# Remainders from GpSimd to VectorE, gathers in a row, and long operations between the steps of a recurrence

## The chip, the cores and the metric

The kernel runs on one core of a Trainium2 chip. The metric is the device time of one execution in microseconds (us); the median of several executions counts. TensorE is called PE in the profile, VectorE DVE, ScalarE ACT, GpSimd POOL and SyncE SP.

## What is computed

Two layers on x of 4 x 512 x 256. The first adds linear attention and a mixture of 16 experts of 176 units (6 chosen per token). The second adds a recurrent layer of 512 hidden units and a mixture of 8 experts (2 chosen) with a shared expert. The core of the second:

```python
x = x + attention(xn) + mixture0(xn)
xn = _layernorm(x)
u = einsum('bsd,hd->bsh', xn, W_in) + b_in
def step(state, u_t):
    s = jnp.tanh(u_t + state * gamma + beta)
    return (s, s)
states = scan(step, zeros, u over the 512 positions)
y = einsum('bsh,dh->bsd', states, W_out) + b_out
routed = sum over the 2 chosen experts of cw * (silu(xn @ wg.T) * (xn @ wu.T)) @ wd.T
shared = (silu(xn @ sg.T) * (xn @ su.T)) @ sd.T
x = x + y + routed + shared
```

## The kernel before, in words

The 512 positions are cut into 4 blocks j of 128 positions; a block has 4 x 128 = 512 tokens. Products are made in fp16 with weights and activations split into a head and a remainder, three matmuls for one (`split_product`, L709). Making a head is a ScalarE copy to fp16, making a remainder a subtraction.

Four dense phases (`run_phase`, L445) compute the first layer, until about 474 us. Then follow 36 units u = 0 to 35 (`UNITS`, L79), numbered n = DENSE0 + u in the code. Units 0 to 2 (S) are thirds of the shared expert for block 0. Units 3 to 26 (R) handle a pair of tiles of 128 sorted tokens each, with the weights of the expert that the tile belongs to. Units 27 to 35 (S) are the shared expert for blocks 1, 2 and 3. Each engine runs its own hand-written program over the units, in order, and waits on semaphores.

**The recurrence** runs beside it. A step is one scan instruction on VectorE (`step`, L1724, which writes zbuf) and one tanh on ScalarE (L1287, which writes RING); each waits for the other. Six steps belong to a unit (`unit_step`, L1297 and L1795), and the other work of these engines stands before, between and after the steps of its unit. The last steps are in unit 33.

**TensorE** in a unit n: first what `UNIT_FRONT` puts at its front (norm_turn, logits, inputs, rank, attend), then the gate and up products of n, with the turning of the pair before (`h_turn`), then the down products of n - 2 (`downs`, L1086). Down products need the remainder hl of their unit.

**The S units' hidden values.** ScalarE makes silu (L1250), VectorE multiplies (`gated`, L1735), ScalarE makes the head hh (`h_head`, L1259), GpSimd makes the remainder hl (`h_tail`, L1871). `gated(n)` waits for the remainder of n - 2, whose buffer it overwrites.

**UNIT_FRONT** (L413) lists what stands at the front of a unit, ahead of its first step. Each engine does its part of an entry: `split_states(j, c)` is ScalarE's head of a quarter of block j's states (L1202) and VectorE's remainder of it (L1637), both needed by `attend(j)` on TensorE (L811), which multiplies the states by W_out; `inputs` is TensorE's product of u and ScalarE's copy of it into RING (L1186); `exp` is ScalarE's exponential for routing; `rows` is ScalarE's copy of xn as fp16 (L1184) and GpSimd's two remainders (L1903). `shared_add` (L1650) adds a block's shared result on VectorE.

**Gathers and combines.** After the tile pairs of a group of two blocks are stored (`store_tiles`, L1938), GpSimd fetches each token's two expert rows by indirect DMA (`gather`, L1917), 32 instructions in all, and VectorE adds them (`combine`, L1664). `GATHERS` and `COMBINES` (L437) say in which unit. The second half, 16 to 31, is for blocks 2 and 3. A block is stored by SyncE (L688) when its combines and additions are done.

## Time and profile before

| | |
|---|---|
| median of 3 executions | 677.58 us (676.92 to 679.07) |
| profiled execution, own time | 680.39 us |
| its span, first to last instruction | 678.8 us |
| PE busy | 624.3 us, 92% |
| DVE busy | 448.0 us, 66% |
| ACT busy | 369.1 us, 54% |
| POOL busy | 247.4 us, 36% |
| mean granted PE clock | 0.977 |
| gathers (W<-yrows), issue to landing | 2.9 us, median of 32 |

Times in the trace count from the start of the span. "Busy" of PE means that matmuls are in the array, at whatever clock. In a timeline a row is: start, duration, engine, line, operation, output<-input, shape, number of merged instructions, and in brackets the idle time before it and what ended it. Starts of units on TensorE in this trace: unit 1 at 476.1, 4 at 490.4, 6 at 504.3, 10 at 537.3, 20 at 581.9, 27 at 622.7, 33 at 648.5, 35 at 658.5.

### The profile page before, as it was taken

The page shows a single profiled execution, that of the slowest core. Times are in us where ns is not written, and L with a number is a line of the kernel's source. Part 1 is how long each engine was busy: PE and PEld are TensorE (multiplying, and loading weights), DVE is VectorE, ACT ScalarE, POOL GpSimd, SP SyncE. Part 2 cuts the span into 40 slices and gives each one's busy share as a digit, 9 for nine tenths or more (in the row PEclk, how much of TensorE's full clock was granted, in tenths as well). Part 3 has the DMA queues.
Part 4 walks back from the last instruction along what each step waited for, and adds up shares of the span by engine and source line. Part 5 has one row for each costly group of instructions (what it writes and reads, how often), then busy time and mean ns, then how long its engine had stood idle before and what let it go on. Part 6 is the DMA issues. An engine that isn't in the chain of part 4 may idle for free. (4 is left out here: it accounts for less than half of the span.)

```text
span 678.8 us, 12642 instructions
## 1 busy us (share of the span) xinstructions
PE 624.3 (92%) x3607; PEld 343.8 (51%) x3607; DVE 448.0 (66%) x1519; ACT 369.1 (54%) x1008; POOL 247.4 (36%) x267
## 2 busy tenths in 40 slices
PE   6999899999999988999999989999877899888985
PEld 2665344544444434444454434454554576656754
DVE  7873876567943767674677775567682756774666
ACT  2445445456446456567556666746456647563550
POOL 5246222222242125532225523223610342653483
PEclk8999999999999999999999999999987899988998
DMA  8103577773495435852556620507322455752133
GB/s 305 60 1 132 188 247 242 246 233 95 141 341 188 153 104 173 267 185 96 177 187 209 218 93 1 214 11 123 87 38 63 93 143 129 174 153 77 40 113 99
DMA packets 91228, 99.06 MB, mean 146 GB/s; under 512 B 30478, under 2 KB 81774, under 8 KB 90734
## 3 DMA queue, kind: packets, MB, share of 16 engines
q10 hardware_dynamic: 45840, 46.40, 20.9%
q1 hardware_dynamic: 39950, 37.21, 19.0%
q0 software_dynamic: 5376, 14.69, 7.2%
q8 instruction: 30, 0.49, 0.3%
q14 instruction: 32, 0.26, 0.1%
HBM read 27.96 MB, written 64.03 MB: 136 GB/s over the span
## 5 line engine op out<-in xcount | busy, mean ns | idle before, releaser
L1876 POOL TENSOR_TENSOR hl<-scr,hh 128x512 f16<-128x512 f32 (+2 forms) x100 | 115.9, 1159 | 288.7 <-ACT hh L1265 287.1
L1295 ACT ACTIVATE RING<-zbuf 128x16 f32<-128x16 f32 x512 | 111.0, 217 | 149.6 <-DVE zbuf L1732 145.3
L714 PE MATMUL G<-xT,W 128*128 128x512 f16 (+2 forms) x600 | 146.3, 380 | 4.9 <-ACT scr L1257 2.9
L714 PE MATMUL U<-xT,W 128*128 128x512 f16 (+2 forms) x600 | 147.2, 382 | 2.7 <-DVE scr L1747 2.7
L1732 DVE TENSOR_TENSOR_SCAN zbuf<-C,RING 128x32 f32<-128x32 f32 x350 | 77.0, 220 | 76.1 <-ACT RING L1295 75.7
L714 PE MATMUL Y<-hh,W 128*128 128x512 f16 x352 | 119.3, 380 | 6.7 <-POOL hl L1876 6.6
L714 PEld LDWEIGHTS U<-xT,W 128*128 128x128 f16 (+3 forms) x600 | 61.4, 103 | 72.4 <-DVE scr L1747 4.0
L714 PEld LDWEIGHTS G<-xT,W 128*128 128x128 f16 (+3 forms) x600 | 60.1, 102 | 69.7 <-issue 5.1
L1753 DVE TENSOR_TENSOR U<-U,CS 128x512 f32<-128x512 f32 x88 | 60.4, 686 | 39.2 <-PE U L714 32.7
L1257 ACT ACTIVATE scr<-G 128x512 f32<-128x512 f32 (+2 forms) x100 | 58.8, 588 | 47.1 <-PE G L714 46.6
L1265 ACT ACTIVATE hh<-scr 128x512 f16<-128x512 f32 (+2 forms) x100 | 61.8, 618 | 28.8 <-DVE scr L1747 26.1
L1747 DVE TENSOR_TENSOR scr<-scr,U 128x512 f32<-128x512 f32 (+2 forms) x100 | 67.3, 673 | 8.6 <-POOL hl L1876 4.7
L714 PE MATMUL Y<-hl,W 128*128 128x512 f16 x176 | 66.8, 379 | 0.0
L714 PEld LDWEIGHTS Y<-hh,W 128*128 128x128 f16 (+1 forms) x352 | 34.4, 98 | 54.1 <-POOL hl L1876 10.7
L1732 DVE TENSOR_TENSOR_SCAN zbuf<-gam,RING 128x32 f32<-128x32 f32 x162 | 38.8, 240 | 23.6 <-ACT RING L1295 23.1
L1945 POOL DMA_DIRECT2D yrows<-scr x48 | 26.8, 559 | 69.6 <-issue 69.0
L1079 PE MATMUL Y<-W,hh 88*128 x192 | 33.8, 279 | 9.7 <-DVE hl L1766 9.7
L714 PE MATMUL Y<-xT,W 128*128 128x512 f16 x144 | 35.3, 397 | 1.0 <-DVE gexp L1437 1.0
L1912 POOL DMA_INDIRECT xrows<-XR,row_id x32 | 33.0, 1031 | 8.0 <-issue 8.0
L1926 POOL DMA_INDIRECT W<-yrows,row_id x32 | 31.9, 998 | 8.9 <-issue 6.7
L1042 PE MATMUL U<-W,BD 128*128 x144 | 26.9, 325 | 5.8 <-DVE scr L1760 3.6
L1042 PE MATMUL U<-W,CS 128*128 x144 | 27.9, 333 | 4.1 <-DVE scr L1760 3.5
(195 smaller groups left out, 849.9 us busy)
## 6 DMA issues: line engine op xcount, KB each, us to landing
xrows<-zeros ACTq DMA_DIRECT2D x15, 1280.0 KB, 6.1
yrows<-zeros ACTq DMA_DIRECT2D x12, 1536.0 KB, 6.0
stage<-weights SPq DMA_DIRECT2D x20, 384.0 KB
yrows<-scr POOLq DMA_DIRECT2D x48, 128.0 KB
yrows<-zeros ACTq DMA_DIRECT2D x3, 1408.0 KB, 5.6
stage<-weights SPq DMA_DIRECT2D x14, 256.0 KB
parked<-RING SPq DMA_DIRECT2D x1, 3520.0 KB, 12.7
W<-parked SPq DMA_DIRECT2D x1, 3520.0 KB, 11.6
```

Source lines behind the costliest of these rows:

```text
L714: last = nc.tensor.matmul(bank_, w(wp), act(ap), start=start and n == 0, stop=stop and n == count - 1)
L1042: last = nc.tensor.matmul(U[t][:, 0:2 * FE], XG[r % RING_XG][:, t, xp * KD + kd, :], w[:, :, :, at:at + FE].rearrange("p o g n -> p (o g) n"),
L1079: last = nc.tensor.matmul(bank_[:, t * DIM:(t + 1) * DIM], act[ap][0:HF, a, at:at + P], routed_down[0:HF, half, wp, DS(experts[n][t], 1), ...
L1257: nc.scalar.activation(sg[a][rows, :], G[rows, :], ACT.Silu, scale=1.0 / W_SCALE).then_inc(silu_done, 1)
L1265: nc.scalar.activation(hh[rows, a, :], h32[a][rows, :], ACT.Copy).then_inc(hhead_done, 1)
L1295: nc.scalar.activation(RING[:, (t + 1) % RING_T, ::2], zbuf[:, 1::2], ACT.Tanh).then_inc(state_done, 1)
L1732: nc.vector.tensor_tensor_scan(zbuf[:, :], held_gamma if held else gam[:, :], RING[:, t % RING_T, :], 0.0, ALU.mult, ALU.add)\
L1747: nc.vector.tensor_tensor(h32[a][rows, :], sg[a][rows, :], U[a][rows, :], ALU.mult).then_inc(gated_done, 1)
L1753: nc.vector.tensor_tensor(U[a][:, :], U[a][:, :], spread_slot(phase), ALU.mult).then_inc(weighed_done, 1)
L1876: nc.gpsimd.tensor_tensor(hl[rows, a, :], h32[a][rows, :], hh[rows, a, :], ALU.subtract)\
L1912: nc.gpsimd.indirect_dma_start(xrows, bass.IndirectOffsetOnAxis(row_id[:, j, b, k:k + 1], 0), XR[:, b, :], None).then_inc(scattered, 16)
L1926: nc.gpsimd.indirect_dma_start(YG[:, i % RING_YG, :], None, yrows, bass.IndirectOffsetOnAxis(row_id[:, j, b, k:k + 1], 0))\
```

## The change

Four things, all in the units.

1. The remainders of units 27 to 35 (from `LATE` on) are made by VectorE (`late_tail_of`), that of n - 1 after step 4 of unit n; they count on a semaphore of their own, `late_tail`, and `tail_through` sends TensorE and `gated` to it. GpSimd makes no remainder after unit 2.
2. Gathers 16 to 31 are issued in a row by GpSimd at unit 30, instead of three per unit from 30 to 35.
3. Combines: 4 at the end of each of units 32, 33 and 34 (3 at 32 and 33 before), 4 after the last unit (10 before). The addition of block 2's shared result moves from after the last unit to the front of unit 35, on VectorE ahead of its last two halves of `split_states`.
4. `UNIT_GAPS` puts long operations behind a step of a unit, instead of at a unit's front: ScalarE's and VectorE's halves of `split_states` behind steps 3 and 5, and in other units than before (block 1: units 1 to 4 instead of 6 to 9; block 2: 20 to 23 instead of 21 to 24), the copies of the inputs one by one behind steps 0 and 2 of units 7 and 8, `exp` behind step 4 of unit 6 (front of 7 before), `rows` behind steps 3 and 5 of unit 5.

```diff
+        late_tail = sem("late_tail")
...
-            5: [("shared_add", (0, Y[0])), ("norm_turn", (7, Y[1])), ("rows", (3, 0))],
-            6: [("logits", (7, Y[1][1])), ("rows", (3, 1)), ("split_states", (1, 0))],
-            7: [("inputs", (3, 0, Y[1])), ("exp", (7,)), ("split_states", (1, 1))],
-            8: [("inputs", (3, 2, Y[1])), ("split_states", (1, 2))],
-            9: [("rank", (3, Y[1][1])), ("split_states", (1, 3))],
+            5: [("shared_add", (0, Y[0])), ("norm_turn", (7, Y[1]))],
+            6: [("logits", (7, Y[1][1]))],
+            7: [("inputs", (3, 0, Y[1]))],
+            8: [("inputs", (3, 2, Y[1]))],
+            9: [("rank", (3, Y[1][1]))],
...
-            21: [("split_states", (2, 0))],
...
-            35: [("split_states", (3, 2)), ("split_states", (3, 3))],
+            35: [("shared_add", (2, Y[0])), ("split_states", (3, 2)), ("split_states", (3, 3))],
...
-        GATHERS = {**{18 + n: (2 * n, 2 * n + 2) for n in range(8)}, 30: (16, 19), 31: (19, 22), 32: (22, 25),
-                   33: (25, 28), 34: (28, 31), 35: (31, 32)}
-        COMBINES = {**{19 + n: (2 * n, 2 * n + 2) for n in range(8)}, 32: (16, 19), 33: (19, 22)}
-        COMBINED_BEFORE = (0, 16, 22)
+        GATHERS = {**{18 + n: (2 * n, 2 * n + 2) for n in range(8)}, 30: (16, 32)}
+        COMBINES = {**{19 + n: (2 * n, 2 * n + 2) for n in range(8)}, 32: (16, 20), 33: (20, 24), 34: (24, 28)}
+        UNIT_GAPS = {(5, 3): ("rows", (3, 0)), (5, 5): ("rows", (3, 1)),
+                     (7, 0): ("input_copy", (3, 0, Y[1][0])), (7, 2): ("input_copy", (3, 1, Y[1][1])), (6, 4): ("exp", (7,)),
+                     (8, 0): ("input_copy", (3, 2, Y[1][0])), (8, 2): ("input_copy", (3, 3, Y[1][1])),
+                     **{(1 + c, 3): ("states_head", (1, c)) for c in range(KH)},
+                     **{(1 + c, 5): ("states_tail", (1, c)) for c in range(KH)},
+                     **{(20 + c, 3): ("states_head", (2, c)) for c in range(KH)},
+                     **{(20 + c, 5): ("states_tail", (2, c)) for c in range(KH)}}
+        COMBINED_BEFORE = (0, 16, 28)
...
+        LATE = DENSE0 + 27
...
+            if n >= LATE:
+                return late_tail, dense_units(n + 1) - dense_units(LATE)
...
             def unit_step(u, i):
                 step(TICKS0, SLOTTED * u + i)
+                unit_gap(u, i, gaps)
...
+            def late_tail_of(n):
+                a, rows = n % 2, slice(0, rows_of(n))
+                dve.wait_ge(hhead_done, dense_units(n + 1))
+                nc.vector.tensor_tensor(hl[rows, a, :], h32[a][rows, :], hh[rows, a, :], ALU.subtract).then_inc(late_tail, 1)
...
                 unit_step(4)
+                if n > LATE:
+                    late_tail_of(n - 1)
...
-            shared_add(2, Y[0])
+            late_tail_of(DENSE0 + len(UNITS) - 1)
...
-                if kind(n - 1) != "R":
+                if kind(n - 1) != "R" and n <= LATE:
                     h_tail(n - 1, (n - 1) % 2)
```

How the order changes, at three places. In these rows a scan stands as SCALAR_TENSOR_TENSOR, and the lines of the changed kernel are its own.

VectorE from unit 34 to the end, before. SH is a half of `split_states`, scr<-scr,U is `gated`, xres<-Y `shared_add`, xres<-W a combine:

```order
L1634 SCALAR_TENSOR_TENSOR SH<-RING,SH 128x16
L1637 SCALAR_TENSOR_TENSOR SH<-RING,SH 128x4x127 x2
L1747 TENSOR_TENSOR scr<-scr,U 120x512
L1637 SCALAR_TENSOR_TENSOR SH<-RING,SH 128x4x127 x2
L1747 TENSOR_TENSOR scr<-scr,U 112x512
L1660 SCALAR_TENSOR_TENSOR xres<-Y,xres 128x512 x2
L1672 SCALAR_TENSOR_TENSOR xres<-W,share_of,xres 128x256 x10
L1660 SCALAR_TENSOR_TENSOR xres<-Y,xres 128x512 x2
```

and now (hl is a remainder):

```order
L1655 SCALAR_TENSOR_TENSOR SH<-RING,SH 128x16
L1658 SCALAR_TENSOR_TENSOR SH<-RING,SH 128x4x127 x2
L1768 TENSOR_TENSOR scr<-scr,U 120x512
L1779 TENSOR_TENSOR hl<-scr,hh 120x512
L1693 SCALAR_TENSOR_TENSOR xres<-W,share_of,xres 128x256 x4
L1681 SCALAR_TENSOR_TENSOR xres<-Y,xres 128x512 x2
L1658 SCALAR_TENSOR_TENSOR SH<-RING,SH 128x4x127 x2
L1768 TENSOR_TENSOR scr<-scr,U 112x512
L1779 TENSOR_TENSOR hl<-scr,hh 120x512
L1779 TENSOR_TENSOR hl<-scr,hh 112x512
L1693 SCALAR_TENSOR_TENSOR xres<-W,share_of,xres 128x256 x4
L1681 SCALAR_TENSOR_TENSOR xres<-Y,xres 128x512 x2
```

A remainder, four combines and the addition of block 2 now stand ahead of the last two halves of `split_states`.

GpSimd from unit 32's remainder of unit 31 to the end, before:

```order
L1876 TENSOR_TENSOR hl<-scr,hh 120x512
L1926 DMA W<-yrows,row_id 128x256 x3
L1876 TENSOR_TENSOR hl<-scr,hh 112x512
L1926 DMA W<-yrows,row_id 128x256 x3
L1876 TENSOR_TENSOR hl<-scr,hh 120x512
L1926 DMA W<-yrows,row_id 128x256 x3
L1876 TENSOR_TENSOR hl<-scr,hh 120x512
L1926 DMA W<-yrows,row_id 128x256
L1876 TENSOR_TENSOR hl<-scr,hh 112x512
```

and now, from the last store of a tile on:

```order
L1973 TENSOR_LOAD tile_row
L1973 ISA x2
L1974 ISA
L1974 DMA yrows<-scr 128x256
L1955 DMA W<-yrows,row_id 128x256 x16
```

Nothing stands between the gathers any more.

ScalarE in units 6 and 7, before, from the last two steps of unit 6 on (RING<-zbuf is a step's tanh, scr<-U a tile's silu, scr<-Y the copy of a result, hh<-C a head):

```order
L1295 ACTIVATE RING<-zbuf 128x16 x2
L1193 ACTIVATE RING<-Y,ubias 128x4x128 x2
L1153 ACT_TABLE_LOAD
L1153 ACTIVATE gexp<-gexp 128x4x8
L1202 ACTIVATE SH<-RING 128x4x127
L1295 ACTIVATE RING<-zbuf 128x16
L1285 ACTIVATE scr<-Y 128x512
L1295 ACTIVATE RING<-zbuf 128x16
L1271 ACT_TABLE_LOAD
L1271 ACTIVATE scr<-U 128x176
```

and now, from step 4 of unit 6 on:

```order
L1314 ACTIVATE RING<-zbuf 128x16
L1168 ACT_TABLE_LOAD
L1168 ACTIVATE gexp<-gexp 128x4x8
L1314 ACTIVATE RING<-zbuf 128x16 x2
L1211 ACTIVATE RING<-Y,ubias 128x4x128
L1304 ACTIVATE scr<-Y 128x512
L1314 ACTIVATE RING<-zbuf 128x16
L1290 ACT_TABLE_LOAD
L1290 ACTIVATE scr<-U 128x176
L1314 ACTIVATE RING<-zbuf 128x16
L1211 ACTIVATE RING<-Y,ubias 128x4x128
L1296 ACTIVATE hh<-C 88x512
```

The exp stands behind step 4 of unit 6, and each copy of the inputs behind a step of unit 7; the half of `split_states` has gone from here.

## Rows read from the trace of the kernel before

**Rows 1.** windows: length, busy us of PE, PEld, DVE, ACT, POOL, clock, DMA share, GB/s
```profile
478.24:537.29 59.05, 46.12 (x305) 30.18 (x303) 36.07 (x147) 35.21 (x100) 14.60 (x18) 0.88 0.28 60
517.84:524.64 6.80, 6.80 (x23) 3.25 (x24) 2.45 (x22) 4.35 (x10) 1.08 (x2) 0.50 0.20 59
```

**Rows 2.** ScalarE's timeline, front of unit 23: start us, us, operation [idle before]
```profile
596.47 0.22 ACT L1295 ACTIVATE RING<-zbuf 128x16 f32<-128x16 f32 x1
596.98 0.22 ACT L1295 ACTIVATE RING<-zbuf 128x16 f32<-128x16 f32 x1 [0.29 <-DVE zbuf L1732]
597.10 1.09 ACT L1202 ACTIVATE SH<-RING 128x512 f16<-128x512 f32 x1
599.43 0.22 ACT L1295 ACTIVATE RING<-zbuf 128x16 f32<-128x16 f32 x1 [1.23 <-DVE zbuf L1732]
```

**Rows 3.** VectorE's timeline, same place
```profile
596.86 1.04 DVE L1672 SCALAR_TENSOR_TENSOR xres<-W,share_of,xres 128x256 f32<-128x256 f32 x2
598.23 1.04 DVE L1637 SCALAR_TENSOR_TENSOR SH<-RING,SH 128x512 f16<-128x512 f32 x1 [0.33 <-ACT SH L1202]
```

**Rows 4.** ScalarE's timeline in unit 5 and at the fronts of units 7 and 8
```profile
498.01 1.06 ACT L1184 ACTIVATE XR<-scr 128x1024 f16<-128x1024 f32 x1
...
509.15 0.22 ACT L1295 ACTIVATE RING<-zbuf 128x16 f32<-128x16 f32 x1 [0.42 <-DVE zbuf L1732]
510.91 2.44 ACT L1193 ACTIVATE RING<-Y,ubias 128x512 f32<-128x512 f32 x2 [1.53 <-PE Y L714]
513.37 1.28 ACT L1153 ACT_TABLE_LOAD   x1
...
517.04 0.22 ACT L1295 ACTIVATE RING<-zbuf 128x16 f32<-128x16 f32 x1 [1.20 <-DVE zbuf L1732]
...
521.67 0.22 ACT L1295 ACTIVATE RING<-zbuf 128x16 f32<-128x16 f32 x1 [0.71 <-DVE zbuf L1732]
...
528.47 0.22 ACT L1295 ACTIVATE RING<-zbuf 128x16 f32<-128x16 f32 x1 [1.21 <-DVE zbuf L1732]
```

**Rows 5.** TensorE's timeline ahead of unit 8
```profile
517.84 0.60 PE L1079 MATMUL Y<-W,hh 88*128 x2 [3.44 <-DVE hl L1766]
...
520.37 4.87 PE L714 MATMUL Y<-xT,W 128*128 128x512 f16 x12
```

**Rows 6.** GpSimd's timeline, units 28 to 35
```profile
632.04 1.15 POOL L1876 TENSOR_TENSOR hl<-scr,hh 120x512 f16<-120x512 f32 x1 [6.47 <-ACT hh L1265]
...
653.38 1.01 POOL L1926 DMA_INDIRECT W<-yrows,row_id  x1 [0.30 <-DVE xres L1672]
654.70 1.27 POOL L1926 DMA_INDIRECT W<-yrows,row_id  x1 [0.30 <-issue]
...
667.12 0.97 POOL L1926 DMA_INDIRECT W<-yrows,row_id  x1 [0.16 <-issue]
```

**Rows 7.** VectorE's timeline, units 28 to the end
```profile
632.18 1.08 DVE L1732 TENSOR_TENSOR_SCAN zbuf<-gam,RING 128x32 f32<-128x32 f32 x1
...
652.70 1.45 DVE L1672 SCALAR_TENSOR_TENSOR xres<-W,share_of,xres 128x256 f32<-128x256 f32 x3
...
657.89 1.97 DVE L1637 SCALAR_TENSOR_TENSOR SH<-RING,SH 128x508 f16<-128x508 f32 x2
...
664.31 7.77 DVE L1672 SCALAR_TENSOR_TENSOR xres<-W,share_of,xres 128x256 f32<-128x256 f32 x10
672.17 1.29 DVE L1660 SCALAR_TENSOR_TENSOR xres<-Y,xres 128x512 f32<-128x512 f32 x2
```

**Rows 8.** TensorE's timeline, units 34 to the end
```profile
657.21 0.28 PE L1013 MATMUL Y<-W,hh 112*128 112x256 f16 x1 [1.12 <-POOL hl L1876]
...
663.52 5.41 PE L826 MATMUL Y<-W,SH 128*128 128x256 f16 x48
```

**Rows 9.** line 100: queue, operation, duration ns min/median/max, first and last start
```profile
L100 POOLq DRAIN  x1: 14130/14130/14130, 664.4 to 664.4; - x1
...
L100 SPq DRAIN  x1: 13/13/13, 676.0 to 676.0; - x1
```

More of the change, by code:

```diff
@@ L469, in run_phase, with unit_gap @@
                         run(k)
+        def unit_gap(u, gap, share):
+            name, args = UNIT_GAPS.get((u, gap), (None, ()))
+            if name in share:
+                share[name](*args)
         def unit_front(u, share):
@@ L1187, in inputs, with input_copy @@
                 for c in range(c0, c0 + 2):
-                    act.wait_ge(u_done, KH * j + c + 1)
-                    if j < 2 and c == 0:
-                        act.wait_ge(parked_out[j], 16)
-                    if j >= 2 and c == 0:
-                        act.wait_ge(z_done, P * (j - 1))
-                    nc.scalar.activation(inputs_of(j, c),
-                                         pair[c - c0][:, :].rearrange("p (b t) -> p b t", b=BATCH), ACT.Identity,
-                                         bias=ubias[:, c:c + 1], scale=1.0 / W_SCALE).then_inc(u_copied, 1)
+                    input_copy(j, c, pair[c - c0])
+            def input_copy(j, c, bank_):
+                act.wait_ge(u_done, KH * j + c + 1)
+                if j < 2 and c == 0:
+                    act.wait_ge(parked_out[j], 16)
+                if j >= 2 and c == 0:
+                    act.wait_ge(z_done, P * (j - 1))
+                nc.scalar.activation(inputs_of(j, c),
+                                     bank_[:, :].rearrange("p (b t) -> p b t", b=BATCH), ACT.Identity,
+                                     bias=ubias[:, c:c + 1], scale=1.0 / W_SCALE).then_inc(u_copied, 1)
             def split_states(j, c):
@@ L1222, in _ @@
                      "sum_copy": sum_copy, "inputs": inputs, "split_states": split_states}
+            gaps = {"rows": rows, "input_copy": input_copy, "exp": exp, "states_head": split_states}
             for s in reversed(range(CHUNK0)):
@@ L1321, in head @@
                     h_head(n, n % 2)
+            in_front = {name: stage_ for name, stage_ in share.items() if name != "inputs"}
             for u in range(len(UNITS)):
                 n = DENSE0 + u
-                unit_front(u, share)
+                unit_front(u, in_front)
                 unit_step(u, 0)
@@ L1800, in unit_step @@
                             share[name](block_, first + each * i + part)
+                    unit_gap(u, i, {"states_tail": split_states})
                 unit_front(u, share)
@@ L1949, in _ @@
                 n = DENSE0 + u
-                if kind(n - 1) != "R":
+                if kind(n - 1) != "R" and n <= LATE:
                     h_tail(n - 1, (n - 1) % 2)
                 unit_front(u, share)
+                for i in range(SLOTTED):
+                    unit_gap(u, i, {"rows": rows})
                 if u >= 3 and kind(n - 3) == "R":
```

10 lines of the change are left out of this document (4 added, 6 removed).

## The prediction

> **What bounds the kernel now.** I read the table of windows first, because no engine bounds all of the stretch that is changed. Units 1 to 9 take 59.05 us, in which TensorE is busy 46.12 us at 0.88 of its clock, and VectorE and ScalarE hardly more than half the time [rows 1]. So nothing is full there: a chain is. It is the recurrence. VectorE makes one scan, ScalarE one tanh, in turn; undisturbed a step takes 0.51 us (tanh at 596.47 and 596.98 [rows 2]), and all other work of both engines stands in a fixed order between these steps. TensorE waits for what comes late behind them: it idles up to 3.44 us (before 517.84), and the 12 matmuls of the second pair of inputs then take 4.87 us [rows 5]. From 517.84 to 524.64 the granted clock is 0.50 [rows 1], the lower level of 1.2 GHz.
>
> The second view is ScalarE's timeline at the fronts of units [rows 2, 4]. A front piece stops both engines in turn. Split of states in unit 23: tanh 596.98, ScalarE's half 1.09, then VectorE's half 1.04 [rows 3], next tanh 599.43: 2.45 us for a step instead of 0.51, so 1.94 us lost. At the front of unit 7 the step takes 7.89 us (509.15 to 517.04), at that of unit 8 6.80 us (521.67 to 528.47) [rows 4].
>
> The third view is the end. TensorE there waits for GpSimd's remainders (1.12 us before 657.21 [rows 8]; two more such waits nearby), since each stands behind three gathers on GpSimd's queue, one per 1.3 us [rows 6]. VectorE runs the last 10 combines from 664.31 to 672.08, held up by gathers that land late (ten at 0.48 would be 4.8 us), and the last addition from 672.17 [rows 7]. Last of all, the closing rows of the queues [rows 9]: SyncE is done at 676.0, but GpSimd's own drain ends at 664.4 + 14.1 = 678.5 and sets the end of the span.
>
> **The change, part by part.**
>
> *Splits of block 1, units 6 to 9 to units 1 to 4.* Before, 4 x 1.94 = 7.8 us. In gaps, ScalarE's half (1.05) comes after a tanh, while it would wait about 0.3 us for the scan anyway: 0.8 us. VectorE's half (1.0) comes after the scan of the last step, where it would wait about 0.25: 0.75 us. So 4 x 1.55 = 6.2: gain 1.6 us. Nothing hides them in their new place either, as units 1 to 4 are bound by the same chain.
>
> *Copies of the inputs and the exp.* The step at the front of unit 7 took 7.89; less 0.51 for the step and 1.94 for the split (counted) leaves 5.4 us: 1.53 waiting for TensorE, two copies 2.44, table load 1.28 and exp [rows 4]. In gaps the two copies cost 2 x (1.2 - 0.3) = 1.8 and the exp with its load (1.5 - 0.3) = 1.2, and TensorE's products are waited for one step later, when they are there. Gain 5.4 - 3.0 = 2.4. At unit 8: 6.80 - 0.51 - 1.94 = 4.35 before, two copies in gaps 1.7 after: gain 2.65. The other load of a table (back to silu) stays.
>
> *Smaller terms of this region.* ScalarE's copy of xn (498.01, 1.06) stood beside VectorE's work at the front of unit 5 and cost nothing; in the gap it costs 0.8. Against that, VectorE's half of the first split comes to lie beside ScalarE's copy of the sums in unit 2: about 0.5 gained. GpSimd's two remainders of rows still come after the copy and still hold VectorE up; as before. Sum of units 1 to 9: 1.6 + 2.4 + 2.65 - 0.8 + 0.5 = **6.4 us gained**. TensorE has 59.05 - 46.12 = 12.9 us of idle time there, so there is room. Bounds: 3.5 (it waits elsewhere for about as long as the inputs' waits that go) to 10 (its matmuls also get the higher clock back).
>
> *Splits of block 2, units 21 to 24 to 20 to 23.* Here the old place had a merit: the two combines (596.86, 1.04 us) ran under ScalarE's half (597.10) [rows 2, 3]. In the new order VectorE does scan, its half, combines, scan, all in a row: 0.8 + 0.95 + 1.1 - 0.4 = 2.45 against 1.94 per unit, 4 x 0.5 = 2.0 us more, less some waiting for gathers that is now covered. I take **1.5 us lost**, bounds 0 and 2.5. These units are bound by the chain, so it counts.
>
> *Remainders on VectorE, units 27 to 35.* Each costs 0.6 us of VectorE where GpSimd took 1.15. In units 27 to 29 this removes a loss too: the scan at 632.18 took 1.08 instead of 0.22 while GpSimd's remainder ran from 632.04 [rows 6, 7]. A unit's chain becomes about 3.8 us, and TensorE's unit is 3.9: bound by TensorE, no gain, no loss.
>
> *The end.* GpSimd has only gathers now. Seven remainders of 1.15 us (8.1 in all) no longer stand between or just before them: the last gather, issued at 667.12 so far [rows 6], goes out before 659 and lands near 662 (2.9 us, the page's list of issues), before its combine. But VectorE now must do more before the last split of states, on which TensorE's attention of block 3 waits: before, those halves ended at 657.89 + 1.97 = 659.86 [rows 7], and TensorE came only at 663.52 [rows 8]. Added ahead of it from unit 33 on: 5 more combines (2.4), 2 remainders (1.2), the shared addition of block 2 (1.25), a slightly later unit 33 (0.35); saved: a wait of 1.14 for GpSimd. So 659.86 + 5.2 - 1.14 = 663.9. The attention can start at 664.0: the three waits on GpSimd (2.8 us) are gone, and one wait of nearly 4 us takes their place. After idling 3.44 us TensorE got half its clock for 6.8 us [rows 1, 5]. Attention (5.41 us [rows 8]) and the last two products are 8.0 us at full clock; I add 3.4. So TensorE ends near 671.55 + 0.5 + 3.4 = 675.5, VectorE adds the last block until 676.8, the store and SyncE take 2.6 as before (673.46 to 676.0 [rows 7, 9]), end 679.7 instead of 678.8: **0.9 us lost**. Here GpSimd's drain no longer counts. Bounds: 2.5 us gained (no loss of clock: the end is then 676.3), 2.6 lost.
>
> *Sum.* -6.4 + 1.5 + 0.9 = -4.0 us. The profiled execution took 680.39 (span 678.8); the sum gives 676.4 for it. It lay 2.8 above the median of 677.58, so the forecast is 677.58 - 4.0 = **673.6**.
>
> *A rule against the change.* Three combines took 1.45 us from 652.70 (0.48 each) while a gather ran from 653.38 [rows 6, 7], so gathers do not hold VectorE up; one gather took 1.27 instead of 1.01 beside a split [rows 6]. The Trainium skill, page "SBUF — State Buffer", section "Who interferes with whom", says that a VectorE instruction with two SBUF inputs and a GpSimd instruction that reads SBUF exclude each other for the whole instruction. By that rule the scan at 632.18 had to wait, and the trace agrees (1.08 against 0.22); if it held for gathers too, the remainders and combines would be held up beside 16 of them, and the sum would end slower than before. The rows on combines speak against it, and the sum goes by them.
>
> **The rivals.**
>
> *A. The end is not held.* Either TensorE keeps its clock or the attention is ready in time. For: some idle times of 1 to 1.2 us cost it nothing. Against: the sum of VectorE's work above leaves a wait of over 3 us. Time: 673.6 - 3.4 = 670.2.
>
> *B. The early gain is not there.* The same work is still in the chain, moved five units ahead; TensorE's inputs of unit 8 may only start after the second copy, at the gap after the third step of unit 7, and ScalarE then waits in unit 8 for products that come behind them. If only 2.5 us of the 6.4 remain: 673.6 + 3.9 = 677.5, no change.
>
> *C. VectorE is overloaded beside the gathers (slower).* From unit 33 to the attention 8 combines, 3 remainders and 4 halves of splits stand in one row. If each is held for half a gather (0.5 us), 15 x 0.5 = 7.5 us come on top: 681.1. It decides from about 8 such holds on. For: the scan beside GpSimd's arithmetic, and the 1.27. Against: combines at 0.48. The same would result if the change fails to do what it says and gathers in a row land later than their combines; but each would have to take 0.3 us longer than now for that.
>
> **How the numbers follow.** Forecast 0.50 (own range 670.5 to 676.5), A 0.20, B 0.20, C 0.10. The range of 8 in 10 takes in A and B and the bounds: 668.0 to 678.0. About 0.3%, 2.0 us, is what a measurement can tell from no change: faster means below 675.5. From the forecast 0.43, from A 0.19, from B 0.09: 0.71. Same: 0.07 + 0.01 + 0.10 = 0.18. Slower: 0.11.
>
> **What would show it.** Units 1 to 9 should take 52 to 53 us instead of 59.05; the tanh at the front of units 7 and 8 should follow the one before by about 0.5 us, and the idle time before 517.84 shrink. Units 20 to 24 should take 1 to 2 us longer. In the last five units no wait on GpSimd is left, the gathers stand 1.3 us apart, the attention of block 3 starts behind VectorE's last split after 3 to 4 us of idling and at a lowered clock, and SyncE closes the span. The prediction is wrong if units 1 to 9 stay above 56 us, or if combines beside gathers take well over 0.5 us.

## The result and the profile after

| | before | changed |
|---|---|---|
| median of 7 runs, us | 679.07 (676.92 to 680.32) | 676.12 (674.98 to 677.13) |
| profiled execution, us | 680.39, span 678.8 | 675.46, span 673.8 |
| mean granted clock of TensorE | 0.977 | 0.977 |

The ratio of the times is 0.9957, 95% interval 0.9941 to 0.9973: 2.9 us faster, 1.8 to 4.0. The two profiled executions differ by 4.9 us. That of before lay 1.3 above its median and that of the changed kernel 0.7 below; 1.16 of it came before the units even begin.

So I compare traces from unit 0 on. The table lists, from VectorE's timeline of each kernel, when the first scan of a unit starts, counted from the first scan of unit 0, less the same in the kernel before (unit 0 starts at 472.85 there, at 471.69 in the changed kernel). Negative is ahead. The last column is the end of the span. What was edited in each kernel stands with its experiment below.

| kernel | unit 5 | unit 10 | unit 20 | unit 24 | unit 33 | end |
|---|---|---|---|---|---|---|
| changed | +6.28 | -5.09 | -4.46 | -3.26 | -2.31 | -3.76 |
| splits1 | +6.30 | -1.25 | -0.96 | -1.28 | -0.84 | -0.88 |
| gaps19 | +6.31 | -5.08 | -4.65 | -4.48 | -4.47 | -4.49 |
| fronts1 | 0.00 | -5.55 | -5.63 | -4.63 | -2.09 | -3.29 |
| tailonly | 0.00 | -0.49 | -0.38 | -0.64 | +0.29 | -0.90 |
| fronts2 | +6.28 | -4.76 | -4.37 | -4.76 | -5.52 | -6.93 |
| spread | 0.00 | -9.61 | -2.99 | -6.17 | -5.23 | -6.75 |
| attfirst | +6.31 | -5.03 | -4.58 | -3.55 | -2.61 | -8.80 |
| best_gaps8 | 0.00 | -9.03 | -7.13 | -7.20 | -6.27 | -12.46 |
| best_fronts6 | +0.01 | -5.54 | -6.04 | -5.97 | -5.17 | -11.37 |
| best_fronts8 | +0.01 | -6.79 | -6.12 | -5.80 | -4.97 | -11.14 |
| hold_gather | +6.32 | -3.50 | -2.79 | -1.74 | -0.81 | +1.70 |
| late_set | +6.25 | -5.04 | -3.09 | -2.06 | -1.13 | +1.43 |

Where two kernels have the same program they keep the same distance to a few hundredths of a us, except where TensorE's clock is at its lower level in one and not in the other. Such a place moves everything behind it by up to 1.7 us, and a single trace can't tell it from an effect: fronts2 gains 1.7 from unit 27 to 28, where it changes nothing. Several such places add up: hold_gather and late_set have the changed kernel's program in all of these units, and still start unit 10 up to 1.6 us and unit 24 up to 1.5 us behind it. So a difference of a few tenths between two rows shows nothing by itself; I use it where several traces agree.

The windows of the changed kernel: units 1 to 9, 20 to 23, 27 to 32, and TensorE's slow stretch at the end (columns as in [rows 1]).

```profile
477.08:531.04 53.96, 44.86 (x305) 30.07 (x303) 37.28 (x146) 34.31 (x100) 15.75 (x18) 0.87 0.25 66
577.18:600.48 23.30, 16.49 (x115) 11.24 (x113) 16.27 (x49) 13.70 (x44) 14.17 (x16) 0.95 0.76 166
617.30:646.80 29.50, 28.55 (x164) 19.54 (x165) 17.93 (x57) 14.68 (x51) 12.27 (x16) 0.94 0.27 86
659.59:663.00 3.41, 3.00 (x15) 2.15 (x16) 3.15 (x7) 0.63 (x1) 0.00 (x0) 0.50 0.13 45
```

The same two later stretches of the kernel before, which were not shown yet:

```profile
582.79:604.90 22.11, 16.69 (x118) 11.71 (x117) 16.78 (x49) 14.25 (x44) 12.84 (x17) 0.96 0.74 173
621.74:650.27 28.53, 27.51 (x157) 18.61 (x158) 16.34 (x51) 14.61 (x51) 13.15 (x16) 0.94 0.22 71
```

Units 1 to 9 took 53.96 us instead of 59.05 [rows 1], units 20 to 23 took 1.2 us more, units 27 to 32 1.0 us more. TensorE's 305 matmuls of units 1 to 9 take 44.86 us instead of 46.12, at a clock that is still 0.87: three quarters of the gain is idle time that went, and one quarter shorter matmul time.

ScalarE's timeline at units 6 to 8, which answers to [rows 4]:

```profile
513.73 1.28 ACT L1168 ACT_TABLE_LOAD   x1
...
515.16 0.20 ACT L1314 ACTIVATE RING<-zbuf 128x16 f32<-128x16 f32 x1
515.65 0.22 ACT L1314 ACTIVATE RING<-zbuf 128x16 f32<-128x16 f32 x1 [0.29 <-DVE zbuf L1753]
515.89 1.15 ACT L1211 ACTIVATE RING<-Y,ubias 128x512 f32<-128x512 f32 x1
```

The tanh at the front of unit 7 follows the one before by 0.49 us where it took 7.89; at the front of unit 8 it is 0.51 (522.08 to 522.59) instead of 6.80. The copy starts at once: the product it needs is there. TensorE, which answers to [rows 5] and [rows 8]:

```profile
492.72 1.94 PE L1057 MATMUL U<-W,BD 128*128 x6 [3.27 <-DVE scr L1786]
...
505.25 0.40 PE L1094 MATMUL Y<-W,hh 88*128 x2 [2.38 <-DVE hl L1792]
...
508.99 1.94 PE L1057 MATMUL U<-W,CS 128*128 x6 [0.80 <-issue]
...
520.53 2.76 PE L729 MATMUL Y<-xT,W 128*128 128x512 f16 x12
...
660.00 6.87 PE L841 MATMUL Y<-W,SH 128*128 128x256 f16 x48 [3.65 <-DVE SH L1658]
```

The products of the inputs run at full clock now (2.76 us instead of 4.87). But a wait of 3.27 us has appeared in unit 3, where the longest was about 1.1 before, and one of 2.38 in unit 5. The granted clock is at half twice, from 492.33 to 499.16 and from 505.99 to 512.82. The attention of block 3 waits 3.65 us and then takes 6.87 instead of 5.41. VectorE ahead of it, which answers to [rows 7], and the closing drains, to [rows 9]:

```profile
651.61 1.97 DVE L1658 SCALAR_TENSOR_TENSOR SH<-RING,SH 128x508 f16<-128x508 f32 x2
...
654.70 2.03 DVE L1693 SCALAR_TENSOR_TENSOR xres<-W,share_of,xres 128x256 f32<-128x256 f32 x4
656.82 1.29 DVE L1681 SCALAR_TENSOR_TENSOR xres<-Y,xres 128x512 f32<-128x512 f32 x2
658.03 1.91 DVE L1658 SCALAR_TENSOR_TENSOR SH<-RING,SH 128x508 f16<-128x508 f32 x2
```

```profile
L100 POOLq DRAIN  x1: 21597/21597/21597, 643.2 to 643.2; - x1
...
L100 SPq DRAIN  x1: 13/13/13, 673.6 to 673.6; - x1
```

Four combines and an addition, 3.3 us, stand between the two pairs of splits on which TensorE waits. GpSimd's drain ends at 643.2 + 21.6 = 664.8 and SyncE, at 673.6, closes the span: before, SyncE was done at 676.0 and the span went on to 678.8.

### The profile page after: what moved, and what is told of

Its sections match the earlier page's. It is cut to its first block and busy times, and to the rows that moved or that the text cites. A ratio compares the mean times of both kernels' runs of the same rounds, so it can differ in the third digit from the quotient of the medians.

```text
span 673.8 us, 12642 instructions
## 1 busy us (share of the span) xinstructions
PE 622.6 (92%) x3607; PEld 344.4 (51%) x3607; DVE 447.5 (66%) x1528; ACT 367.9 (55%) x1008; POOL 238.8 (35%) x258
## 5 line engine op out<-in xcount | busy, mean ns | idle before, releaser
L1905 POOL TENSOR_TENSOR hl<-scr,hh 128x512 f16<-128x512 f32 (+2 forms) x91 | 105.4, 1158 | 281.1 <-ACT hh L1284 281.1
L1753 DVE TENSOR_TENSOR_SCAN zbuf<-gam,RING 128x32 f32<-128x32 f32 x162 | 36.8, 227 | 28.9 <-ACT RING L1314 28.4
L1955 POOL DMA_INDIRECT W<-yrows,row_id x32 | 33.5, 1046 | 11.7 <-issue 7.6
L1057 PE MATMUL U<-W,BD 128*128 x144 | 28.4, 338 | 8.4 <-DVE scr L1786 5.1
L729 PE MATMUL Y<-xT,W 128*128 128x512 f16 x144 | 33.2, 379 | 1.0 <-DVE gexp L1458 1.0
```

The lines of the kernel that those rows point to most:

```text
L729: last = nc.tensor.matmul(bank_, w(wp), act(ap), start=start and n == 0, stop=stop and n == count - 1)
L1057: last = nc.tensor.matmul(U[t][:, 0:2 * FE], XG[r % RING_XG][:, t, xp * KD + kd, :], w[:, :, :, at:at + FE].rearrange("p o g n -> p (o g) n"),
L1753: nc.vector.tensor_tensor_scan(zbuf[:, :], held_gamma if held else gam[:, :], RING[:, t % RING_T, :], 0.0, ALU.mult, ALU.add)\
L1905: nc.gpsimd.tensor_tensor(hl[rows, a, :], h32[a][rows, :], hh[rows, a, :], ALU.subtract)\
L1955: nc.gpsimd.indirect_dma_start(YG[:, i % RING_YG, :], None, yrows, bass.IndirectOffsetOnAxis(row_id[:, j, b, k:k + 1], 0))\
```

## The experiments

### One part of the change at a time

**gaps19**: on the kernel before, only the entries of `UNIT_GAPS` for units 1 to 8 and their removal from the fronts; against the changed kernel:

```diff
-        LATE = DENSE0 + 27
+        LATE = DENSE0 + len(UNITS)
...
-                     **{(20 + c, 3): ("states_head", (2, c)) for c in range(KH)},
-                     **{(20 + c, 5): ("states_tail", (2, c)) for c in range(KH)}}
+                     }
```

with the tables of gathers, combines and fronts from unit 21 on as before.

> The kernel before with the early part of the change alone: splits of block 1, copies of the inputs, exp and the rows of block 3 in gaps of units 1 to 8; the splits of block 2 and the whole end as before. Theory (the parts add up): units 1 to 9 take about 54 us as in the changed kernel (53.96) instead of 59.05, units 20 to 24 stay at 22.1, and the program gains 5.1 us, about 674.0. Rival (the early gain is swallowed later, since units 10 to 27 are bound by something else): the gain at the end is under 2.5 us, over 676.5.

673.54 us, ratio to before 0.9926 (0.9901 to 0.9950), 5.0 us faster, as the theory said. The window of its units 1 to 9, and of units 20 to 23:

```profile
476.19:530.17 53.98, 44.58 (x305) 30.01 (x303) 37.34 (x146) 34.28 (x100) 15.76 (x18) 0.87 0.25 66
576.10:598.38 22.28, 17.82 (x128) 12.35 (x128) 16.72 (x49) 14.23 (x44) 13.16 (x17) 1.00 0.64 170
```

The 5.08 us of unit 10 are 4.47 at unit 33 and 4.49 at the end. The early gain isn't swallowed; this part alone brings at least all that the change wins, and its interval lies on the better side of that of the changed kernel with a small overlap.

**splits1**: on the kernel before, only the splits of block 1 in gaps.

```diff
-            6: [("logits", (7, Y[1][1])), ("rows", (3, 1)), ("split_states", (1, 0))],
+            6: [("logits", (7, Y[1][1])), ("rows", (3, 1))],
...
+        UNIT_GAPS = {**{(1 + c, 3): ("states_head", (1, c)) for c in range(KH)},
+                     **{(1 + c, 5): ("states_tail", (1, c)) for c in range(KH)}}
```

> The kernel before with the splits of block 1 alone in gaps of units 1 to 4; inputs, exp, rows and all else as before. Theory (the run with these splits at the fronts and the inputs in gaps was already 5.55 us faster by the start of unit 10, so the splits' place is worth nothing): the start of unit 10 is within 1 us of before. By the prediction: 2.1 us earlier (1.6 and 0.5). Rival (either move alone relieves the crowded fronts of units 7 and 8, and the two gains overlap): 3 to 5 us earlier.

A single run; unit 10 starts 1.25 us earlier, which is more than the "within 1 us" of my theory and less than the prediction's 2.1. Units 1 to 4 lose 6.30, units 5 to 9 win 7.55. The prediction's 7.8 for four splits at fronts and 6.2 for four in gaps are nearly what this shows.

**fronts1**: the changed kernel with the splits of block 1 back at the fronts of units 6 to 9; the inputs, exp and rows stay in gaps.

```diff
-            6: [("logits", (7, Y[1][1]))],
-            7: [("inputs", (3, 0, Y[1]))],
+            6: [("logits", (7, Y[1][1])), ("split_states", (1, 0))],
+            7: [("inputs", (3, 0, Y[1])), ("split_states", (1, 1))],
...
-                     **{(1 + c, 3): ("states_head", (1, c)) for c in range(KH)},
-                     **{(1 + c, 5): ("states_tail", (1, c)) for c in range(KH)},
```

> The changed kernel with the splits of block 1 back at the fronts of units 6 to 9, copies of the inputs, exp and rows left in the gaps. Theory (the prediction's terms): the splits' place is worth 1.6 us and the inputs' 5.05 less 0.8, so this is 1.6 us slower than the changed kernel, about 677.7. Rival A (the splits' place is the gain, because the fronts of units 7 and 8 were overloaded): about 5 us slower, 681. Rival B (splits in units 1 to 4 delay work that TensorE needs there): no slower, or up to 1.5 us faster.

673.95 us, ratio to before 0.9921 (0.9896 to 0.9946), by the ratios 2.4 us faster than the changed kernel, with a small overlap of the intervals. Unit 10 starts 5.55 us ahead of before (5.54 in best_fronts6, which has the same program so far), 0.46 ahead of the changed kernel, against the 1.6 behind that I expected: rival B. The six traces with the splits in units 1 to 4 and the inputs in gaps have 3.50 to 5.09 there, so none of them shows the move as a gain, and the size of the loss is not sure. Windows of units 1 to 9, splits1 first, then fronts1:

```profile
477.44:535.24 57.80, 46.52 (x305) 30.63 (x303) 36.77 (x146) 34.59 (x100) 15.61 (x17) 0.85 0.24 60
```

```profile
477.98:531.49 53.51, 41.70 (x305) 27.82 (x303) 35.37 (x147) 34.13 (x100) 14.61 (x18) 0.97 0.27 66
```

The inputs, exp and rows alone bring 5.55 us, the splits alone 1.25, both together 5.09. The two don't add up. The clock column (0.50 is 1.2 GHz of 2.4) shows what differs: with the splits left where they were, TensorE has 0.97 of its clock and its 305 matmuls take 41.70 us; with the splits in units 1 to 4 it has 0.87 and 44.86.

Which of the changed kernel's two stretches at half clock costs the chain something is read from the lengths of the units, from first scan to first scan. For the first, no cost shows: units 3 and 4 take 14.35 us where it lasts 6.83 us (changed) and 14.36 where it lasts 3.41 (fronts2). The second does, in unit 6. The table has all traces with the inputs in gaps and no split in unit 6 or at the front of unit 7; spread, best_fronts8 and best_gaps8 have no split before unit 8.

| kernel | half clock in units 5 to 7, us | unit 6, us |
|---|---|---|
| spread, best_fronts8 | none | 5.08, 5.07 |
| best_gaps8 | 3.41 | 5.49 |
| changed, gaps19, fronts2, attfirst | 6.83 | 6.26 to 6.29 |
| late_set | 6.83 | 6.10 |
| hold_gather | 10.24 | 7.15 |

best_gaps8 and spread are the same program up to unit 14, so the 0.41 us between them is the clock alone. Unit 6 of the changed kernel, then of spread, and what ScalarE waits for in the changed kernel:

```profile
509.10:515.38 6.28, 6.28 (x33) 4.14 (x33) 2.94 (x10) 4.12 (x12) 1.94 (x3) 0.70 0.13 46
```

```profile
503.56:508.64 5.08, 5.08 (x36) 3.22 (x34) 3.01 (x11) 3.97 (x12) 1.93 (x3) 1.00 0.18 40
```

```profile
511.82 0.59 ACT L1296 ACTIVATE hh<-G 88x512 f16<-88x512 f32 x1 [0.40 <-PE G L1077]
...
513.28 0.32 ACT L1290 ACTIVATE scr<-U 128x176 f32<-128x176 f32 x1 [0.77 <-PE U L1057]
```

TensorE is busy in all of unit 6 in both kernels, so nothing hides what its clock loses there: six of its matmuls take 1.94 us (508.99) where they take 1.07 in spread, and ScalarE's two waits for its products, 0.40 + 0.77 = 1.17 us, which spread doesn't have, are the 1.20 that the unit is longer. Unit 8 starts 12.38 us ahead of before in spread and 4.73 in the changed kernel, so by then the four splits in units 1 to 4 have cost 7.65 us: 6.28 in units 1 to 4, 1.20 in unit 6 and 0.16 in unit 7.

In splits1 the clock is at half for 10.24 us from 505.76 on, and ScalarE at the front of unit 7 waits 2.32 us for TensorE's product instead of 1.53 [rows 4]:

```profile
517.95 1.14 ACT L1213 ACTIVATE RING<-Y,ubias 128x512 f32<-128x512 f32 x1 [2.32 <-PE Y L731]
```

**tailonly**: on the kernel before, only the end (remainders on VectorE, gathers in a row, combines and the shared addition of block 2 ahead of the last splits). `UNIT_GAPS` is empty and the fronts up to unit 24 are those of before:

```diff
-            35: [("split_states", (3, 2)), ("split_states", (3, 3))],
+            35: [("shared_add", (2, Y[0])), ("split_states", (3, 2)), ("split_states", (3, 3))],
...
+        LATE = DENSE0 + 27
```

> The kernel before with the end of the change alone: remainders of the last nine units on VectorE, 16 gathers in a row, combines and the shared addition of block 2 ahead of the last splits. By the two traces the end from unit 27 on gained 0.6 us. Theory: 0.6 us faster, about 678.5; the attention of block 3 waits 3.5 to 4 us for VectorE's last split, TensorE gets half its clock for about 3.4 us (1.7 us lost), and GpSimd's drain closes before SyncE, which gives back about 2.7 us. By the prediction: 0.9 us slower, about 680.0. Rival (the change's gain sits in the end): over 2.5 us faster, under 676.6.

678.50 us, ratio 0.9997 (0.9983 to 1.0012): no change that can be measured, as the theory's 678.5 said. By the trace it is 0.9 us ahead, but 0.69 of that is there at unit 27 already (-0.69), where its program is still that of before; from unit 27 to the end it gains 0.2 (fronts1 0.2, changed 0.5). TensorE ends 1.95 us later than before, against unit 0 (672.97 - 472.32 = 200.65, before 671.55 - 472.85 = 198.70), and SyncE takes the end from GpSimd's drain.

```profile
663.26 7.08 PE L840 MATMUL Y<-W,SH 128*128 128x256 f16 x48 [3.68 <-DVE SH L1657]
```

**fronts2**: the changed kernel with the splits of block 2 back at the fronts of units 21 to 24.

```diff
+            21: [("split_states", (2, 0))],
+            22: [("split_states", (2, 1))],
+            23: [("split_states", (2, 2))],
+            24: [("split_states", (2, 3))],
...
-                     **{(20 + c, 3): ("states_head", (2, c)) for c in range(KH)},
-                     **{(20 + c, 5): ("states_tail", (2, c)) for c in range(KH)}}
+                     }
```

> The changed kernel with the splits of block 2 back at the fronts of units 21 to 24. Theory (beside the combines the front is the better place): units 20 to 24 take 22.1 us instead of 23.3 and the program is 1.2 us faster than the changed kernel, about 674.9. Rival (the longer units are chance or are given back before the end): same as the changed kernel, 676.1. Third: 1.9 x 4 less 1.55 x 4 = 1.6 us slower, 677.7, if gaps are better here too.

674.28 us, ratio to before 0.9943 (0.9923 to 0.9963). By the trace units 20 to 23 take 21.72 us instead of 23.30, and unit 24 starts 1.50 us earlier than in the changed kernel:

```profile
577.60:599.32 21.72, 18.87 (x127) 12.97 (x125) 16.82 (x50) 14.25 (x44) 13.05 (x17) 0.92 0.68 175
```

The front is the better place beside the combines. Units 20 to 23 take 23.1 to 23.3 us in the five traces with these splits in gaps of units 20 to 23 (changed, fronts1, attfirst, hold_gather, late_set) and 21.7 to 22.4 in the eight with them at the fronts of units 21 to 24, about 1.1 us less; the 1.5 of fronts2 is the upper end. The timed runs of the two kernels (0.9 us apart by the ratios, intervals overlap) don't settle it by themselves. In the changed kernel the combines now follow VectorE's half, while the scan waits behind both:

```profile
587.11 1.02 DVE L1658 SCALAR_TENSOR_TENSOR SH<-RING,SH 128x512 f16<-128x512 f32 x1
588.04 1.05 DVE L1693 SCALAR_TENSOR_TENSOR xres<-W,share_of,xres 128x256 f32<-128x256 f32 x2
```

### The wait at the end

**attfirst**: the changed kernel, with the last combines and the addition behind the splits.

```diff
-            35: [("shared_add", (2, Y[0])), ("split_states", (3, 2)), ("split_states", (3, 3))],
+            35: [("split_states", (3, 2)), ("split_states", (3, 3))],
...
-        COMBINES = {**{19 + n: (2 * n, 2 * n + 2) for n in range(8)}, 32: (16, 20), 33: (20, 24), 34: (24, 28)}
+        COMBINES = {**{19 + n: (2 * n, 2 * n + 2) for n in range(8)}, 32: (16, 20), 33: (20, 24)}
-        COMBINED_BEFORE = (0, 16, 28)
+        COMBINED_BEFORE = (0, 16, 24)
...
             late_tail_of(DENSE0 + len(UNITS) - 1)
+            shared_add(2, Y[0])
```

> The changed kernel, but the combines 24 to 31 and the shared addition of block 2 stand behind the last splits of states on VectorE instead of ahead of them. Theory (the attention waits 3.65 us for VectorE, and TensorE then loses 1.7 us at half its clock): four combines (2.0 us) and the addition (1.3) leave VectorE's row ahead of the last split, TensorE's wait falls from 3.65 us to under 1 us and no half clock follows; TensorE ends about 4.5 us earlier, VectorE is done with the combines before the last product, so SyncE ends 4.5 us earlier: about 671.6. Rival (the 8 combines plus additions then end last on VectorE): the wait goes but the end moves by under 2 us, since the last addition stands behind combines: about 675.

670.99 us, ratio to before 0.9867 (0.9842 to 0.9891): 9.0 us faster than before, some 6 faster than the changed kernel, and the two intervals are far apart. TensorE's attention, then VectorE's work behind its last splits:

```profile
657.90 5.41 PE L841 MATMUL Y<-W,SH 128*128 128x256 f16 x48 [0.38 <-DVE SH L1658]
```

```profile
661.23 3.98 DVE L1693 SCALAR_TENSOR_TENSOR xres<-W,share_of,xres 128x256 f32<-128x256 f32 x8
666.18 1.29 DVE L1681 SCALAR_TENSOR_TENSOR xres<-Y,xres 128x512 f32<-128x512 f32 x2 [0.97 <-PE Y L1028]
```

The wait fell from 3.65 to 0.38 and the attention from 6.87 to 5.41: 3.27 + 1.46 = 4.73 us, and from unit 33 to the end the kernel gained 4.74 on the changed one. The eight combines are done 1 us before the last product, so nothing stands behind them.

### What GpSimd's drain depends on

Two edits of the changed kernel. **hold_gather**, in GpSimd's loop over the gathers:

```diff
+                    if i == K1 * BATCH * BLOCKS - 1:
+                        pool.wait_ge(attend_done, 2 * BLOCKS)
                     gather(i)
```

**late_set**, behind the last gather:

```diff
+            pool.wait_ge(attend_done, 2 * BLOCKS)
+            nc.gpsimd.memset(zeros[:, 0:16], 0.0).then_inc(zeros_made, 1)
```

> The changed kernel with the last of the 16 gathers held back until TensorE's attention of block 3 is done (about 666.7). Theory (GpSimd's closing drain lasts about 9 to 10 us behind its last gather, and closed the program of before): the gather ends near 667.8, the drain near 677 to 678, the span is about 678 instead of 673.8, while SyncE itself is only 0.5 to 2 us later. Rival (the drain of before was only long because GpSimd waited for the other engines): the drain ends with SyncE, span about 675.

> The changed kernel with one small set instruction (16 columns of an unused tile, no transfer) on GpSimd behind the same point, the end of TensorE's attention. Theory (the drain's 9 to 10 us belong to the gathers): nothing changes, span about 673.8. Rival (they belong to any last instruction of GpSimd): the drain ends near 676 to 677 and the span is about 676.5.

Single runs: 680.21 and 681.26 us, spans 678.6 and 679.6. GpSimd's last instruction and the drains of hold_gather, then of late_set:

```profile
668.16 0.94 POOL L1955 DMA_INDIRECT W<-yrows,row_id  x1 [13.01 <-PE Y L841]
```

```profile
L100 POOLq DRAIN  x1: 10408/10408/10408, 667.9 to 667.9; - x1
...
L100 SPq DRAIN  x1: 13/13/13, 675.3 to 675.3; - x1
```

```profile
670.02 0.11 POOL L1989 MEMSET zeros<- 128x16 bf16 x1 [12.63 <-PE Y L841]
```

```profile
L100 POOLq DRAIN  x1: 9382/9382/9382, 670.0 to 670.0; - x1
L100 PEldq DRAIN  x1: 2157/2157/2157, 670.5 to 670.5; - x1
L100 DVEq DRAIN  x1: 1261/1261/1261, 672.9 to 672.9; - x1
...
L100 SPq DRAIN  x1: 13/13/13, 676.7 to 676.7; - x1
```

The drain ends 9.2 us behind the late gather (669.1, 678.3) and 9.3 behind the small set (670.13, 679.4). My theory, that the time belongs to gathers, is wrong: it comes behind each kind of last instruction that was tried. In the changed kernel it is 9.2 behind the last gather (655.6, 664.8), and in the kernel before 9.2 behind the last remainder (669.3, 678.5). In both runs the drain, and not SyncE, ends the span. Some of the rest is clock: the attention took 7.08 and 8.16 us in them. Whether a program without any gather has these 9 us was not tried.

### Where a split is cheap

**spread**: the changed kernel with the splits in the same gaps of other units.

```diff
-                     **{(1 + c, 3): ("states_head", (1, c)) for c in range(KH)},
-                     **{(1 + c, 5): ("states_tail", (1, c)) for c in range(KH)},
-                     **{(20 + c, 3): ("states_head", (2, c)) for c in range(KH)},
-                     **{(20 + c, 5): ("states_tail", (2, c)) for c in range(KH)}}
+                     **{(8 + c, 3): ("states_head", (1, c)) for c in range(KH)},
+                     **{(8 + c, 5): ("states_tail", (1, c)) for c in range(KH)},
+                     **{(15 + c, 3): ("states_head", (2, c)) for c in range(KH)},
+                     **{(15 + c, 5): ("states_tail", (2, c)) for c in range(KH)}}
```

> The changed kernel with the same splits in the same gaps, but of block 1 in units 8 to 11 and of block 2 in units 15 to 18, where TensorE is busy 94% of the time. Theory (a split costs only where the chain of scan and tanh bounds the unit): units 1 to 7 lose the 6.3 us that the splits added there, units 15 to 18 stay at TensorE's 3.9 us each since a chain of 3.3 us has room for part of 1.55, and units 20 to 24 lose 4 x 1.55 to 4 x 1.9; in all 5 to 10 us faster than the changed kernel, 666 to 671. Rival (units 15 to 18 have no room: 3.1 of steps, 1.6 of split and the silu make 5 us against 3.9): each moved split costs 1.1 to 1.6 us in its new place and the whole is within 2 us of the changed kernel, 674 to 678.

673.30 us, ratio to before 0.9905 (0.9883 to 0.9928), about 3.5 us faster than the changed kernel: less than the theory's 5 to 10, more than the rival's 2. Windows of its units 1 to 7 and 15 to 18:

```profile
477.80:515.41 37.61, 31.18 (x238) 21.52 (x237) 26.28 (x109) 23.24 (x73) 12.84 (x14) 1.00 0.31 75
...
555.75:574.92 19.17, 16.72 (x123) 12.13 (x124) 12.80 (x40) 13.76 (x44) 5.46 (x10) 1.00 0.53 130
```

Unit 8 starts 12.38 us ahead of before, and 6.2 of these are left at unit 14, where the changed kernel has 4.8: block 1's splits are worth 1.4 us in the new place. Units 15 to 18 take 4.8 us each instead of 3.8, so a split costs 1.0 there, near the rival's 1.1 to 1.6; moving block 2's splits there bought 1.5 us at unit 24, no more than fronts2.

**Three kernels with all that helped**: the edits of attfirst and fronts2, and the splits of block 1 in gaps of units 8 to 11 (best_gaps8), at the fronts of units 6 to 9 (best_fronts6) or of units 8 to 11 (best_fronts8). On top of the diffs of attfirst and fronts2, and with block 1's entries of `UNIT_GAPS` out, in best_fronts8:

```diff
-            8: [("inputs", (3, 2, Y[1]))],
-            9: [("rank", (3, Y[1][1]))],
-            10: [("scatter", (3, 0)), ("scatter", (3, 1))],
-            11: [("scatter", (3, 2)), ("scatter", (3, 3))],
+            8: [("inputs", (3, 2, Y[1])), ("split_states", (1, 0))],
+            9: [("rank", (3, Y[1][1])), ("split_states", (1, 1))],
+            10: [("scatter", (3, 0)), ("scatter", (3, 1)), ("split_states", (1, 2))],
+            11: [("scatter", (3, 2)), ("scatter", (3, 3)), ("split_states", (1, 3))],
```

> The changed kernel with three edits: splits of block 1 in gaps of units 8 to 11, splits of block 2 at the fronts of units 21 to 24, combines 24 to 31 and the shared addition of block 2 behind the last splits. Theory (parts add up): 1.4 us, 1.5 us and 5.0 us less than the changed kernel between the starts of the units and the end, about 7.9 us faster than it, 667.5 to 669. Rival (TensorE's lower clock takes back what the chains give, since more idle places are short and others long): under 5 us faster than the changed kernel, over 671.

> The same with the splits of block 1 at the fronts of units 6 to 9 as in the kernel before. Theory: 1.0 instead of 1.4 us for that part, about 7.5 us faster than the changed kernel, 668 to 669.5. If the place of block 1's splits decides anything beyond 0.5 us, the two kernels differ by more.

> The same with the splits of block 1 at the fronts of units 8 to 11. Theory: a split at a front costs 1.9 us where the chain bounds and about 1 where TensorE does (units 10 and 11), so this is within 1 us of the other two, 667 to 669.5. Rival (units 8 and 9 are crowded by inputs and rank): 1 to 3 us slower than with gaps.

| | us, median | ratio to before |
|---|---|---|
| best_gaps8 | 668.74 | 0.9867 (0.9845 to 0.9889) |
| best_fronts6 | 668.25 | 0.9864 (0.9838 to 0.9890) |
| best_fronts8 | 668.66 | 0.9855 (0.9831 to 0.9878) |

Before took 677.91 us beside them, so all three are 9 to 10 us faster than it and 6 to 7 faster than the changed kernel by the ratios. In the traces they are 7.4 to 8.7 us ahead of the changed kernel, near the 7.5 to 7.9 expected. Unit 10 starts up to 3.5 us apart in the three, but two of them still have splits of block 1 to come there; at unit 14 they are 1.5 apart and at the end 1.3, which is no more than the clock moves single traces. The medians lie within 0.5 us: block 1's place matters little among these three. Against attfirst (0.9867) the timed runs show no difference, although the traces put them 2.3 to 3.7 us ahead of it; whether the two further edits pay in the median stays open. The edit of attfirst is the one that is shown to count.

## Why the prediction was right, step by step

- **The sum.** Forecast 673.6 with 4.0 us gained; measured 676.12 with 2.9 gained (1.8 to 4.0), and the runs of before had moved up by 1.5 us meanwhile. The sign and the range held. The terms, though, were right only in part: by the trace units 1 to 9 gained 1.3 less than forecast, units 10 to 19 gave back 0.6 that no term had, and from unit 27 on 0.5 was gained where 0.9 lost was forecast. The errors cancelled, so that the sum came this near is luck in part. The working of the end also has a slip: 676.8 + 2.6 is 679.4, not 679.7, so its own terms give 0.6 us lost.
- **Units 1 to 9, 6.4 gained.** Measured 5.09. The 53.96 us lie just outside the 52 to 53 that were to show it.
- **The price of a split in a gap, 1.55.** Units 1 to 4 grew by 6.28 for four splits: 1.57 each on average, but 1.44, 2.05, 0.93 and 1.86 one by one, so the even price is an average and not a mechanism. Of the 0.5 that the first split was to win 0.1 came (1.44 in unit 1), and in unit 2 VectorE's half took 1.77 us (from 486.96) instead of 1.0, beside GpSimd's remainder of 1.15 (from 486.76).
- **Copies and exp, 5.05, less 0.8 for the rows.** Too small: alone these bring 5.55 instead of 4.25. The rows cost 0.17 in unit 5 (6.94 us in fronts1, 6.77 before) and not 0.8, and much of TensorE's time at half clock goes too (3.4 us in units 1 to 9 of fronts1, 13.7 before).
- **The step that failed** is "splits of block 1: gain 1.6", 7.8 at the fronts less 6.2 in gaps. Beside the inputs in gaps the move gains nothing (0.46 lost against fronts1). The splits cost 7.65 in units 1 to 4 and behind them, and 7.2 at the fronts (12.38 - 7.08 = 5.30 for the three ahead of unit 8 in fronts1, 1.89 for the fourth: unit 8 takes 7.18 us there and 5.29 in the changed kernel). I had counted what the splits cost the chain in units 1 to 4, and not what the longer chain does to TensorE: it idles 2.38 us ahead of 505.25, has half its clock for 6.83 us from 505.99 on, and unit 6 takes 1.20 us longer for it. I priced the lower clock only at the end of the program. That the clock fell because of this idle time is not shown: ahead of the same products TensorE idles 1.09 us in fronts1 and 1.08 in best_gaps8, and best_gaps8 still has 3.41 us at half clock behind it. That the half clock lengthens unit 6 is.
- **Units 20 to 24, 1.5 lost.** Measured 1.19 in the windows, 1.50 against fronts2 and about 1.1 over thirteen traces. Right, with its reason: combines that ran under ScalarE's half no longer do.
- **Units 27 to 32, no change and a unit 33 slower by 0.35.** Measured 1.0 lost by unit 33. Units 28 and 29 gained 1.06, since no remainder of GpSimd's holds up a scan there. Units 30 to 32 lost 2.0: VectorE's remainder of 0.67 us now stands between two scans (0.2 to 0.4 us a unit), its product for the hidden values waits 0.18 and 0.25 us for TensorE in units 30 and 31, and unit 32 has a fourth combine (0.6). The shared addition of block 1 stands there in both kernels. TensorE did not notice: it is busy without a wait in units 28 to 32 of both, as "bound by TensorE" says. But the chain is later, and with it all that VectorE does ahead of the last split; the sum had entered 0.35 for this and it measured 0.97.
- **The end, 0.9 lost.** The mechanism was right in each part: no wait on GpSimd, gathers about 1.3 us apart, a wait of "nearly 4 us" (3.65) behind VectorE's last split, half a clock behind it, SyncE closing the span. The size was off: the slow stretch lasted 3.41 us instead of 6.8 and cost 1.46 us instead of 3.4. So from unit 27 on the end gains 0.2 to 0.5 us by the traces, instead of losing 0.9; the timed runs of tailonly show no difference.
- **Rival A** is refuted: the end was held. The 3.4 us that it promised, and more, were there to be had, but only by another order of VectorE's work, as attfirst shows. **Rival B** named a real effect (the gain is smaller since the same work comes five units earlier), but 5.1 us stayed and not 2.5.
- **Rival C** did not happen: four combines beside a row of gathers took 2.03 us (649.56), 0.51 each, and four with no gather beside them the same 2.03 (661.89). The gathers themselves can be held up: one issued at 652.72 took 1.64 us instead of 0.95 beside halves of `split_states`, and one in attfirst 1.84 (655.86). No combine waited for them. GpSimd's arithmetic does hold VectorE up: scans at 508.01 and 509.12 took 0.82 us instead of 0.22 beside its remainder of rows (507.60 to 509.87). The rule of the Trainium skill (page "SBUF — State Buffer", section "Who interferes with whom") fits these scans; by the combines above it must not be carried over to what a gather's issue does to VectorE.

VectorE's two slow scans in the changed kernel:

```profile
508.01 0.82 DVE L1753 TENSOR_TENSOR_SCAN zbuf<-gam,RING 128x32 f32<-128x32 f32 x1
...
509.12 0.82 DVE L1753 TENSOR_TENSOR_SCAN zbuf<-gam,RING 128x32 f32<-128x32 f32 x1
```

GpSimd beside them:

```profile
507.60 2.27 POOL L1932 TENSOR_TENSOR XR<-scr,XR 128x512 f16<-128x512 f32 x2 [13.86 <-ACT XR L1199]
```

## What to carry to other kernels

When a long operation is moved in a chain of two engines, price it in the new place for the third engine too: here TensorE idled 2.4 us ahead of its work, and its lower clock took back 1.2 us in a unit where ScalarE waits for its products, while 6.83 instead of 3.41 us of it in units 3 and 4 made no difference. Work that nobody waits for, such as these combines, belongs behind the operation on which the matmuls wait; look for it whenever the trace shows TensorE idle on VectorE near the end, since that one exchange was worth some 6 us by the ratios and the whole change before it 2.9. And test the parts of a change alone: this one was a gain of 5 us, a loss of 1.1 to 1.5 and an end worth nothing measurable.
